# Decoder layer with softmax attention and routed experts: the product that normalises the probabilities is moved from VectorE to GpSimd

### What does this kernel compute?

```python
# x = layernorm(x + attention over 512 parameter tokens)
def xattn(x, context):                 # HEADS = 16, DIM_HEAD = 64, context: 32 x 64 x 96
    q, k, v = x @ Wq, context @ Wk, context @ Wv      # split into 16 heads
    scores = einsum('bqhd,bkhd->bhqk', q, k) * scale
    attn = softmax(scores, axis=-1)
    out = einsum('bhqk,bkhd->bqhd', attn, v)
    return out @ Wo + bo
x = layernorm(x + xattn(x, context))
# router over 8 experts: each token goes to one expert, 128 -> 512 -> 128 with gelu, times its gate
x = layernorm(x + ffn(x))
```

### What was edited?

The product `pn_sb = pe_sb * pinv` of each of the 16 tiles is issued by GpSimd. In GpSimd's slot it stands last, behind the scatter, the copy of `x1t` and the two operations of `rstd`; the product of tile 0 stands ahead of the slots, and that of the last tile ahead of `rstd(NT - 2)`. What the product waits for, and its semaphore, stay as they were. VectorE's lists lose it and keep their order.

```diff
 # GpSimd
+            def normalise(p):
+                pl.wait_ge(pinv_ok, p + 1)
+                wait(pl, pt_ready, 2 * p)
+                g.tensor_tensor(pn_sb[:, :, :], pe_sb[:, :, :], heads(pinv), ALU.mult).then_inc(pn_ok, 1)
...
                     scatter(p - 1, s - 1)
                 x1t_copy(p + 2, s)
                 rstd(p)
+                normalise(p + 1)
...
             pl.wait_ge(x1t_all_ok, NB)
+            normalise(0)
             for s in range(4):
                 slot(s, s)
...
             slot(NT - 3, 1, last=True)
+            normalise(NT - 1)
             rstd(NT - 2)
             scatter(NT - 3, 1)
             rstd(NT - 1)
 # VectorE
-            def normalise(p):
-                dve.wait_ge(pinv_ok, p + 1)
-                wait(dve, pt_ready, 2 * p)
-                v.tensor_tensor(pn_sb[:, :, :], pe_sb[:, :, :], heads(pinv), ALU.mult).then_inc(pn_ok, 1)
...
                 norm2(p, s)
-                normalise(p + 1)
...
             opening_part(5)
-            normalise(0)
             opening_part(6)
...
             reciprocals(NT - 1)
-            normalise(NT - 1)
             add_x1(NT - 2)
```

More of the change, by code:

```diff
@@ L347, in back, with heads @@
             return (i, u - n) if u >= n else (i - 1, u - n + U)
+        def heads(t):
+            return t[:, :].unsqueeze(2).broadcast_to([P, H, L])
         block = es.enter_context(nc.Block())
@@ L1117, in z_part @@
                 z_copy(v.tensor_copy, bank, q, g, 0, 1).then_inc(z_ok, 1)
-            def heads(t):
-                return t[:, :].unsqueeze(2).broadcast_to([P, H, L])
             def maxes(p):
```

### What did one profiled run look like?

The page is one execution under the profiler, slowest core; times in us unless marked ns, Lnnn a source line. Parts: engine busy times, 40 slices in busy tenths (PEclk is TensorE's granted clock), DMA queues, the critical chain, the costliest instruction groups (busy, mean ns, idle before and its releaser), DMA issues.

```text
span 302.1 us, 7107 instructions
## 1 busy us (share of the span) xinstructions
PE 277.0 (92%) x2142; PEld 220.8 (73%) x2145; DVE 226.1 (75%) x748; ACT 207.1 (69%) x513; POOL 89.1 (29%) x148
## 2 busy tenths in 40 slices
PE   7997999999999999999999999999795879999940
PEld 3896998678777777877877876876464369999930
DVE  2456786798988887887887887887984728788860
ACT  2892549688978978988978988888472246676620
POOL 4014353100112202202202202202203105787884
PEclk9997999999999999999999999999998799999995
DMA  3999110000000000000000000000550121221110
GB/s 109 366 393 403 49 28 0 2 0 2 13 12 10 25 0 11 23 2 9 25 0 9 9 0 9 9 3 9 150 148 9 28 47 44 59 55 53 47 33 8
DMA packets 12875, 16.72 MB, mean 55 GB/s; under 512 B 1693, under 2 KB 10527, under 8 KB 12592
## 3 DMA queue, kind: packets, MB, share of 16 engines
q1 hardware_dynamic: 11456, 13.98, 14.0%
q0 software_dynamic: 1248, 2.14, 2.2%
q10 hardware_dynamic: 144, 0.26, 0.2%
HBM read 11.61 MB, written 5.22 MB: 56 GB/s over the span
## 4 chain that ended last, share of the span: by engine, by line
PE 67%; DVE 10%; issue 7%; POOL 6%; DMA 4%; ACT 3%; DVEq 1%; POOLq 1%; SPq 0%; ACTq 0%
PE b L683 9%; PE b L718 9%; PE b L629 6%; PE b L637 5%; PE b L630 5%; PE b L631 5%; PE b L639 5%; PE b L638 5%; PE b L695 4%; POOL out L518 3%; PE b L579 2%; PE b L816 2%; PE b L825 2%; POOL kp_all L527 1%; PE b L600 1%
## 5 line engine op out<-in xcount | busy, mean ns | idle before, releaser
L337 ACT ACTIVATE z_all<-b 64x256 f32<-64x256 f32 x184 | 69.6, 378 | 6.6 <-PE b L639 3.4
L479 POOL DMA_INDIRECT routed_rows<-row,posi x16 | 16.8, 1049 | 119.4 <-DVE posi L1194 119.0
L902 ACT ACTIVATE kp_all<-b 128x512 f32<-128x512 f32 x64 | 37.7, 596 | 17.2 <-PE b L631 15.5
L629 PE MATMUL b<-ctxt_hi,a_hi 96*128 96x256 f32 x128 | 39.6, 309 | 0.4 <-DVE split L1094 0.4
L630 PE MATMUL b<-ctxt_lo,a_hi 96*128 96x256 f32 x128 | 36.1, 282 | 0.0
L983 ACT ACTIVATE kp_all<-b,kp_all 128x128 f32<-128x128 f32 x92 | 26.4, 371 | 14.1 <-PE b L816 13.5
L631 PE MATMUL b<-ctxt_hi,a_lo 96*128 96x256 f32 x128 | 36.0, 281 | 0.0
L337 DVE COPY z_all<-b 64x256 f32<-64x256 f32 x72 | 29.8, 414 | 5.1 <-PE b L639 4.1
L683 PE MATMUL b<-kp_all,x1t 128*64 128x512 f32 x128 | 31.0, 605 | 1.8 <-POOL x1t L465 1.5
L718 PE MATMUL b<-z_all,pt_sb 128*64 128x128 f32 x512 | 31.5, 276 | 0.4 <-ACT pt_sb L923 0.3
L718 PEld LDWEIGHTS b<-z_all,pt_sb 128*64 128x64 f32 x512 | 27.7, 137 | 4.7 <-issue 2.3
(11 more groups left out here) (142 smaller groups left out, 576.9 us busy)
## 6 DMA issues: line engine op xcount, KB each, us to landing
ew_all<-in_experts SPq DMA_DIRECT2D x1, 2576.0 KB, 16.4
routed_rows<-pad_row SPq DMA_DIRECT2D x8, 264.0 KB, 3.1
w_all<-in_w SPq DMA_DIRECT2D x1, 2048.0 KB, 20.6
kp_all<-routed_rows SPq DMA_DIRECT2D x23, 66.0 KB, 1.8
x_in<-in_x SPq DMA_DIRECT2D x2, 512.0 KB, 6.1
x1t_all<-in_xt SPq DMA_DIRECT2D x3, 256.0 KB, 4.1
ctxt<-in_ctxt SPq DMA_DIRECT2D x8, 96.0 KB, 2.4
z_all<-in_wqt SPq DMA_DIRECT2D x1, 512.0 KB, 7.2
```

The costliest lines, as they stand in the source:

```text
L337: return copy(z_all[L * h2:L * (h2 + 1), q, pair, b, 2 * four:2 * four + 2, :], src, *how)
L629: mm(half, ah, ctxt_hi[:, q, :], start=True, stop=False)
L902: m = a(kp_all[:, q, 2 * g[2]:2 * g[2] + 2, :], bank.rearrange("p (c t) -> p c t", t=256), ACT.Copy)
```

### How long did it take before?

| | |
|---|---|
| median of 3 runs | 303.58 us (301.66 to 304.55) |
| profiled execution, its own time | 304.39 us |
| its span in the trace | 302.1 us |
| TensorE matmul (PE) busy | 277.0 us, 92% |
| VectorE (DVE) busy | 226.1 us, 75% |
| ScalarE (ACT) busy | 207.1 us, 69% |
| GpSimd (POOL) busy | 89.1 us, 29% |
| PE busy in tenths, 40 slices of the span | 7997999999999999999999999999795879999940 |
| DVE busy in tenths | 2456786798988887887887887887984728788860 |
| POOL busy in tenths | 4014353100112202202202202202203105787884 |

### Did it help?

Slower: a run takes 5.1% more time than it did.

With the product on GpSimd the kernel took 318.38 us (median of 4 runs, 316.91 to 319.37), against 303.1 us before (median of 4 runs, 301.66 to 304.55). The ratio is 1.0513 with a 95% interval of 1.0472 to 1.0555. The prediction was 304.5 us, with a range of 302.3 to 307.0 us.

A forecast was written before the change was run, and what follows sets the result against it. The prediction took TensorE to set the pace in the middle slots, which stay unchanged. Drain and opening sum to +1.4 - 0.2 - 0.3 = +0.9 us, giving 304.5 us, range 302.3 to 307.0 us.

The forecast's parts named there:

- TensorE sets the pace, and taking the product off VectorE frees time that nothing waits for: Middle slots: TensorE's busy digits are 9, VectorE's 7 to 9; the product ends 3.1 us before TensorE transposes it.
- The product takes 2.6 us on GpSimd: Product of 128x1024 elements on GpSimd: twice the 1310 ns of a 128x512 bias addition, against 1.22 us on VectorE.
- On GpSimd it ends more than 2 us ahead of the transposes that need it: Middle slot shown: GpSimd is free from 150.3 us, the product ends near 152.9 us, 2.4 us ahead of the transposes.
- The middle slots should keep their pace: Middle slots: no time lost, as the product ends early enough and GpSimd, busy 2 tenths, can hold it.
- The strongest rival: Middle slots: product takes 6 us, about 1 us late in 14 slots, about 321 us; slower by over 1%: 0.16.
- The drain costs 1.2 us and the opening wins 0.3 us: Last tiles: 1.4 us added at tile 15, less 0.2 us won before; opening: VectorE's copies and maxima move up, 0.3 us.

### Why was the prediction wrong?

The main cause: the product on GpSimd holds back one VectorE instruction that was not part of the change, the normalisation of the router's input (128x128 elements, SBUF to SBUF), until the product has ended. It was held in 14 of 16 tiles and took 1545 ns in the mean of all 16 against 346 ns before, 19.2 us more in sum. TensorE, which transposes its output next in program order and had little time to spare, stood still for it for 13.6 us in all, and its matmuls not at all before. With one more semaphore wait, which starts the product after that normalisation, and the product still on GpSimd, the kernel took 301.81 us against 303.11 us for the kernel before beside it. With the overlap left in place and the normalisation issued in a form that also writes an accumulator (it left out the multiplication by the inverse deviation), it took 303.23 us. With the product behind the normalisation and a reduction of 1.2 us ahead of it, so that it came late without being held, it took 318.98 us.

Step by step:

- *TensorE sets the pace, and taking the product off VectorE frees time that nothing waits for.* Right. With the product behind the normalisation the gain was 0.35% (interval 0.1% to 0.6%), though VectorE had lost 19.5 us of products, and twelve middle slots took 133.3 us against 133.1 us before.
- *The product takes 2.6 us on GpSimd.* Too long: 1.89 us. The estimate doubled a bias addition of half the size, 1.31 us. GpSimd's busy digits in the middle slots were 0 to 2 before, and not 2 throughout, which leaves the step as it is.
- *On GpSimd it ends more than 2 us ahead of the transposes that need it.* Right: in one middle slot it ended at 147.6 us and its transposes began at 151.55 us, and over the whole kernel TensorE's matmuls waited for it once, for 0.6 us.
- *The middle slots should keep their pace.* This is the step that failed. It looked only at the moved instruction: when it starts, how long it takes, who needs its result. It did not ask what VectorE does in the same 1.9 us. The product sits right behind the inverse square root on GpSimd, and the normalisation on VectorE waits for that same inverse square root. The semaphores that the product waits for were already up, so GpSimd went on at once and VectorE came second: by 0.05 to 0.07 us in eight of the 14 slots and by 0.5 to 0.6 us in the six others, where a copy from PSUM stood before the normalisation. Each slot then lost 1.17 us: twelve of them took 147.1 us against 133.1 us.
- *The strongest rival: GpSimd and VectorE slow each other at SBUF and the kernel takes about 321 us.* The place of the conflict was right, but any outcome slower by over 1% was given only 0.16. That 321 us is near the measured 318.38 us is in part luck: 14 slots at about 1 us each, on the 303.58 us of the kernel before, come to 317.6 us, and the prediction doesn't say where the rest comes from. Its mechanism was wrong: it had the product stretched to 6 us and TensorE waiting for `pn_sb`. The product kept its 1.9 us in every tile (1891 to 1904 ns), and the loser was VectorE.
- *The drain costs 1.2 us and the opening wins 0.3 us.* Near: 1.25 us lost over the last two tiles and 0.7 us won up to the first, from one profile of each kernel. The drain's loss is made up otherwise than forecast, as a held normalisation is a part of it: with the product behind the normalisation the same stretch lost 0.7 us.

The Trainium skill, page "SBUF — State Buffer", section "Who interferes with whom", has the rule behind this: VectorE's second pair of SBUF ports is GpSimd's only one, and whoever issues first keeps it for the whole instruction while the other "fully blocks". By that section a copy, cast or `tensor_scalar` that runs in a mode with both ports needs the pair, an instruction with two SBUF inputs needs its read side, and reductions, `tensor_scalar` with an accumulator, and all with at most one SBUF input outside those modes don't. The runs agree in each form that they show: the normalisation (1.93 us held, 0.35 us free), the cast of `ctxt` (1.37 us against 0.29 us) and a product of two SBUF tensors of only 128x8 elements (1.30 us against 0.17 us) were held, and the accumulator form (0.41 us) and the copies from PSUM were not. Ports as such are not seen in a trace; the end of the hold at the end of the product, and the dependence on the form, are.

### What carries over to other kernels?

Before work moves between VectorE and GpSimd, look at what the other engine runs during the moved instruction, and above all at an instruction that is released by the same semaphore: a short VectorE instruction from SBUF to SBUF can be held for the whole of a long GpSimd one, however small it is. If its result is next on the critical engine's list, most of the hold is paid: here 13.6 us of the 19.2 us. Order the pair with one semaphore wait so that the short critical one goes first, and let the hold fall on something with slack: here that turned 5% slower into no loss, with a median 0.35% below that of the kernel before.

### What was not expected of the hardware?

- GpSimd multiplied 128x1024 elements by a broadcast of 16 values in 1.89 us, 1.85 ns per column, where its addition of a bias over 128x512 took 1.31 us in the same trace, 2.6 ns per column. The two differ in operation and in which operand repeats; which of these makes the difference wasn't tried.
- The length of a hold doesn't depend on the size of the held instruction. In the drain a product of 128x8 elements, which takes 0.17 us by itself, took 1.30 us beside GpSimd's product, and two statistics instructions ahead of it passed unhindered. From the timeline of the kernel after:

```profile
238.76 1.90 POOL L479 TENSOR_TENSOR pn_sb<-pe_sb,pinv 128x1024 f32<-128x1024 f32 x1 [5.42 <-DVE pinv L1145]
...
238.86 0.29 DVE L1156 BATCH_NORM_STATS2 st<-r 128x6 f32<-128x128 f32 x1
...
239.28 0.18 DVE L1158 BATCH_NORM_AGGREGATE mv<-st 128x2 f32<-128x6 f32 x1
239.38 1.30 DVE L1189 TENSOR_TENSOR placed<-place,oh_b 128x8 f32<-128x8 f32 x1
```
